# The third chunk's convolution as one matmul per half and shifted products, with new instruction orders

**Trace summary.** How to read it: one execution, slowest core, us unless ns; L and a number is a source line. 1 busy time by engine, 2 the same in 40 slices (tenths; PEclk the granted TensorE clock), 3 DMA queues, 4 the chain that set the end, 5 groups by cost and what they waited for, 6 DMA issues and landing times.

```text
span 246.3 us, 3336 instructions; the slowest of 8 cores (239.7 to 246.3 us)
## 1 busy us (share of the span) xinstructions
PE 194.3 (79%) x764; PEld 123.1 (50%) x764; DVE 187.2 (76%) x602; ACT 164.0 (67%) x311; POOL 146.9 (60%) x115
## 2 busy tenths in 40 slices
PE   8699999499889999569999778631543475799994
...
DVE  1460167978796569989699998399999999997354
ACT  2330455899688599987893689999589565512461
POOL 1000000398209965899996999999999999701000
PEclk9799999869977999959999999975555559999999
...
DMA packets 12863, 40.97 MB, mean 166 GB/s; under 512 B 1638, under 2 KB 2230, under 8 KB 12588
## 3 DMA queue, kind: packets, MB, share of 16 engines
...
## 4 chain that ended last, share of the span: by engine, by line
PE 40%; DVE 16%; POOL 16%; issue 11%; ACT 11%; DMA 3%; ACTq 1%; SPq 0%; POOLq 0%; DVEq 0%
POOL drive L973 15%; PE GRAPH L423 11%; ACT RING L705 5%; PE HS L423 5%; DVE HS L871 4%; DMA xn<-in_x 3%; DVE drive L859 3%; PE GRAPH L571 3%; DVE drive L863 3%; PE SPARE L472 2%; DVE prod L885 2%; PE SPARE L557 2%; PE SPARE L479 2%; ACT L589 2%; PE SPARE L467 2%
## 5 line engine op out<-in xcount | busy, mean ns | idle before, releaser
L973 POOL TENSOR_TENSOR drive<-dtu,b_row 128x1024 f32<-128x1024 f32 (+2 forms) x72 | 139.8, 1969 | 8.2 <-DVE drive L863 5.6
L705 ACT ACTIVATE RING<-after,a_neg 128x512 f32<-128x512 f32 (+2 forms) x140 | 78.5, 591 | 24.1 <-DVE HS L871 20.6
L423 PE MATMUL GRAPH<-adj_sb,xn 128*128 128x512 f32 (+2 forms) x128 | 51.3, 551 | 0.0
L863 DVE SCALAR_TENSOR_TENSOR drive<-RING,drive 128x256 f32<-128x256 f32 (+2 forms) x76 | 38.0, 537 | 7.0 <-ACT RING L705 6.8
L423 PEld LDWEIGHTS GRAPH<-adj_sb,xn 128*128 128x128 f32 x128 | 25.3, 204 | 23.6 <-issue 20.3
L981 POOL TENSOR_TENSOR h_t<-h_t,consts 128x6 f32<-128x6 f32 (+1 forms) x3 | 0.6, 205 | 55.1 <-ACT h_t L638 55.1
L859 DVE SCALAR_TENSOR_TENSOR drive<-RING,drive 128x256 f32<-128x256 f32 (+1 forms) x64 | 29.7, 481 | 3.5 <-ACT RING L705 2.5
L871 DVE TENSOR_TENSOR_SCAN HS<-RING,state,drive 128x128 f32<-128x128 f32 x64 | 27.9, 476 | 0.1
L472 PE MATMUL SPARE<-h_t,w_tap 128*128 128x512 f32 (+1 forms) x48 | 22.1, 617 | 4.5 <-issue 4.5
L542 PE MATMUL SPARE<-x_now,w 128*85 128x128 f32 (+1 forms) x64 | 12.3, 354 | 12.9 <-DVE th L925 9.8
L589 ACT ACT_TABLE_LOAD x14 | 18.0, 1283 | 3.9 <-PE RING L542 2.0
...
## 6 DMA issues: line engine op xcount, KB each, us to landing
...
```

Of the source, the lines that this page charges most:

```text
L423: pe.matmul(GRAPH_OF[k][:, 0:T], xn[:, i, :], src[:, i % PIECE[k], :], start=(i == 0), stop=(i == JT - 1))\
L705: act.activation(bank_[:, 0:T], after[:, b, h, 1:T + 1], ACT.Exp, scale=a_neg[:, h, n:n + 1])\
L863: dve.scalar_tensor_tensor(mine[:, 0:W], bank_[:, 0:W], 1.0, mine[:, 0:W], ALU.mult, ALU.mult, accum_out=into[:, h, n:n + 1]).then_inc(S[" ...
L973: pool.tensor_tensor(drive[:, at % DRIVES, :, 0:T], dtu[:, k % 2, :, 0:T], over(rows[:, row, :].unsqueeze(1), [P, HALVES, T]), ALU.mult)\
```

**Timings so far.**

- time, median of 3 runs: 247.91 us (247.21 to 248.82)
- the profiled execution's own time: 248.12 us
- its span, slowest core (core 0): 246.3 us
- spans of the 8 cores: 239.7 to 246.3 us
- busy PE / DVE / ACT / POOL: 194.3 / 187.2 / 164.0 / 146.9 us
- drive products on POOL (L973): 72, 139.8 us busy, 8.2 us idle before them
- matmuls of the convolution on PE (L472): 48 passes, 22.1 us
- shares of the chain that ended last: PE 40%, DVE 16%, POOL 16%, ACT 11%

**Computes.**

```python
h = relu(adj @ layernorm(x) @ gcn_w + gcn_b)            # adj 2048x2048
h = layernorm(h) * ln_g + ln_b
xc, z = split(h @ w_in)                                 # 256 channels each
xconv = sum(xpad[k:k + L] * conv_w[:, k] for k in range(4)) + conv_b
u = silu(xconv)
dt, B, C = softplus((u @ w_xp)[:, :8] @ w_dt + b_dt), (u @ w_xp)[:, 8:24], (u @ w_xp)[:, 24:]
hst = exp(dt * A) * hst + dt * B * u                    # per row, channel and one of 16 states
y = (hst @ C + u * D_skip) * silu(z)
x = x + y @ w_out
out = x + sum over the top 2 experts of gate * (silu(xn @ w1.T) * (xn @ w3.T)) @ w2.T    # xn = layernorm(x)
```

**Modification.** Chunk 2 joins chunks 0 and 1 in the way of its convolution: `CONV_AFTER` is now `range(3)`, so that its 8 matmuls become 2 over 387 columns, and 2 ScalarE passes and 6 VectorE products (L783) are added; the taps' folded weights are still made, for chunks 3 and 4. ScalarE's first write of u waits for the buffer's last reader two chunks before. The orders of all five engines are new. Of them the lines around chunks 1 and 2, and the start:

```diff
     "sp": """
-        load_cst:0@0 load_x:0-2@0 load_conv:0@0 load_x:3@0 load_cst:1@0 load_adj:0-3@0 load_adj:0-2@1 load_w:0@0
-        load_adj:3-7@1 load_adj:0@2 load_own:0@0 load_ffn:0@0 store_b:0@0 load_b:0-1@0 load_adj:1-2@2 load_b:2@0
-        load_adj:3-7@2 load_adj:0@3 store_b:0@1 load_adj:1@3 load_b:0@1 load_adj:2-3@3 load_b:1@1 load_adj:4@3
...
+        load_x:0@0 load_cst:0-1@0 load_conv:0@0 load_x:1-3@0 load_adj:0-3@0 load_adj:0-2@1 load_w:0@0 load_adj:3-7@1
+        load_own:0@0 load_ffn:0@0 load_adj:0@2 store_b:0@0 load_adj:1-2@2 load_b:0-2@0 load_ffn:1@0 load_adj:3-7@2
+        load_adj:0@3 store_b:0@1 load_adj:1-2@3 load_b:0-2@1 load_adj:3@3 load_b:3@1 load_adj:4-6@3 load_b:4-5@1
...
     "pe": """
-        warm:0-9@0 xt:0@0 warm:10@0 wc:0@0 warm:11-12@0 xt:1-2@0 xw:0-1@0 warm:13@0 xt:3@0 xw:2@0 graph:0@0 xw:3@0
...
-        spread:2-3@0 var:0@1 x:0-1@1 graph:0-4@2 xp:0@1 graph:5-6@2 dt:0@1 graph:7-9@2 dt:1@1 graph:10-15@2 center:0@2
-        var:0@2 spread:0-2@1 graph:0-3@3 spread:3@1 x:0-1@2 own.z:0@0 xp:0@2 graph:4@3 dt:0-1@2 graph:5-15@3
...
+        warm:0-14@0 wc:0@0 xt:0@0 warm:15@0 xt:1-2@0 xw:0@0 xt:3@0 xw:1-2@0 graph:0-8@0 xw:3@0 graph:9-15@0
...
+        graph:11@1 dt:1@0 graph:12-15@1 spread:0-1@0 center:0@1 spread:2@0 var:0@1 spread:3@0 x:0-1@1 graph:0-2@2
+        xp:0@1 graph:3-6@2 dt:0-1@1 graph:7-15@2 center:0@2 var:0@2 spread:0-3@1 graph:0-1@3 x:0-1@2 graph:2-5@3
+        own.z:0@0 xp:0@2 graph:6@3 dt:0-1@2 graph:7-15@3 center:0@3 var:0@3 x:0-1@3 graph:0-1@4 xp:0@3 own.y_skip:0@0
...
     "act": """
...
-        graph_g:0@2 graph_sq:0@2 decay:24-25@0 graph_rows:0@2 decay:26-28@0 graph_h:0@2 decay:29-31@0 decay:0-10@1
-        x:0-1@2 own.z:0@0 decay:11-13@1 abs:0@2 decay:14@1 ew:0@2 decay:15@1 low:0@2 decay:16@1 ln:0@2 abs:1@2 ew:1@2
...
+        decay:25-26@0 graph_g:0@2 decay:27-29@0 graph_sq:0@2 decay:30-31@0 graph_rows:0@2 fade:0@1 decay:0-2@1
+        graph_h:0@2 decay:3-7@1 conv:0@2 decay:8-9@1 conv:1@2 x:0-1@2 own.z:0@0 decay:10-15@1 abs:0@2 decay:16@1
...
     "dve": """
...
-        q:0@1 dt:0@1 q:1@1 after:0@1 dt:1@1 dtu:0-1@1 after:1@1 sum:22-25@0 drive:0@1 graph_norm:0@2 sum:26-27@0
-        drive:1@1 sum:28-31@0 drive:2@1 sum:0-4@1 drive:3@1 sum:5-10@1 xp:0@2 sum:11-14@1 top:0@2 sum:15-16@1 q:0@2
-        dt:0@2 top:1@2 after:0@2 sum:17@1 q:1@2 sum:18-23@1 dt:1@2 dtu:0-1@2 sum:24@1 after:1@2 sum:25-31@1
...
+        q:0@1 dt:0@1 top:1@1 after:0@1 q:1@1 dtu:0@1 dt:1@1 sum:25-27@0 after:1@1 sum:28-29@0 dtu:1@1 sum:30-31@0
+        drive:0@1 graph_norm:0@2 drive:1@1 sum:0-2@1 drive:2-3@1 sum:3-4@1 conv:0-1@2 sum:5-8@1 xp:0@2 sum:9-16@1
+        top:0@2 sum:17@1 q:0@2 dt:0@2 top:1@2 after:0@2 sum:18-20@1 dtu:0@2 sum:21-22@1 q:1@2 sum:23@1 dt:1@2 sum:24@1
+        dtu:1@2 sum:25@1 after:1@2 sum:26-31@1 graph_norm:0@3 sum:0-1@2 scan:0-1@2 sum:2-3@2 scan:2-3@2 own.prod:0@0
...
     "pool": """
-        set:0@0 pad:0@0 pad:0@1 drive:4-15@0 pad:0@2 drive:4-14@1 fade:0@1 drive:15@1 drive:0-1@2 state:0@1 fade:0@2
...
+        set:0@0 pad:0@0 pad:0@1 drive:4-15@0 drive:4@1 pad:0@2 drive:5-12@1 fade:0@1 drive:13-15@1 drive:0-1@2
...
         SETS, ROUTE = 6, 5
-        CONV_AFTER = range(2)
+        CONV_AFTER = range(3)
         VAR_HS = 2
...
                 elif what == "conv":
                     act.wait_ge(S["pe_x"], 2 * k + i + 1)
+                    if k >= 2:
+                        act.wait_ge(S["dve_dtu"], 2 * (k - 2) + i + 1)
                     act.activation(u[:, b, i, 0:T], spare(f"x{i}", k)[:, PRE:PRE + T], ACT.Identity, scale=taps[:, i * TAPS + PRE:i * TAPS + PRE + 1])\
                        .then_inc(S["act_conv"], 1)
```

More of the change, by code:

```diff
@@ L72 @@
     "sp": """
-        load_cst:0@0 load_x:0-2@0 load_conv:0@0 load_x:3@0 load_cst:1@0 load_adj:0-3@0 load_adj:0-2@1 load_w:0@0
-        load_adj:3-7@1 load_adj:0@2 load_own:0@0 load_ffn:0@0 store_b:0@0 load_b:0-1@0 load_adj:1-2@2 load_b:2@0
-        load_adj:3-7@2 load_adj:0@3 store_b:0@1 load_adj:1@3 load_b:0@1 load_adj:2-3@3 load_b:1@1 load_adj:4@3
-        load_b:2@1 load_adj:5-7@3 load_b:3-4@1 load_adj:0@4 store_b:0@2 load_b:5@1 store_c:0@0 load_b:0-2@2 load_c:0@0
-        load_b:3-4@2 load_adj:1-4@4 load_b:5-6@2 load_adj:5@4 load_b:7@2 load_adj:6-7@4 store_b:0@3 load_b:0-4@3
@@ L78 @@
-        load_ffn:1@0 load_b:5-6@3 load_ffn:2-5@0 store_b:0@4 store_c:0@1 load_b:7@3 load_b:0@4 load_ffn:6@0 load_b:1@4
-        load_c:0@1 load_b:2-7@4 store:0@0 store:0@1""",
-    "pe": """
-        warm:0-9@0 xt:0@0 warm:10@0 wc:0@0 warm:11-12@0 xt:1-2@0 xw:0-1@0 warm:13@0 xt:3@0 xw:2@0 graph:0@0 xw:3@0
-        graph:1-12@0 warm:14@0 graph:13-15@0 warm:15@0 graph:0@1 center:0@0 graph:1@1 var:0@0 graph:2@1 tap:0@0
-        graph:3-4@1 x:0-1@0 tap:1@0 graph:5-8@1 xp:0@0 graph:9-10@1 dt:0-1@0 graph:11-15@1 spread:0-1@0 center:0@1
-        spread:2-3@0 var:0@1 x:0-1@1 graph:0-4@2 xp:0@1 graph:5-6@2 dt:0@1 graph:7-9@2 dt:1@1 graph:10-15@2 center:0@2
-        var:0@2 spread:0-2@1 graph:0-3@3 spread:3@1 x:0-1@2 own.z:0@0 xp:0@2 graph:4@3 dt:0-1@2 graph:5-15@3
[L86 to L92, removed]
@@ L93 @@
-    "act": """
[L94 to L97, removed]
-        graph_g:0@2 graph_sq:0@2 decay:24-25@0 graph_rows:0@2 decay:26-28@0 graph_h:0@2 decay:29-31@0 decay:0-10@1
-        x:0-1@2 own.z:0@0 decay:11-13@1 abs:0@2 decay:14@1 ew:0@2 decay:15@1 low:0@2 decay:16@1 ln:0@2 abs:1@2 ew:1@2
[L100 to L108, removed]
@@ L109 @@
-    "dve": """
-        warm:0@0 center:0@0 stats_x:0-2@0 scale_x:0-1@0 stats_x:3@0 scale_x:2-3@0 graph_norm:0@0 conv:0-1@0 xp:0@0
-        fold:0-1@0 top:0-1@0 prep:0@0 q:0@0 dt:0@0 q:1@0 dtu:0@0 dt:1@0 after:0@0 dtu:1@0 after:1@0 drive:0@0 sum:0@0
-        drive:1-2@0 graph_norm:0@1 sum:1-3@0 drive:3@0 sum:4-7@0 conv:0-1@1 sum:8-12@0 xp:0@1 sum:13-21@0 top:0-1@1
-        q:0@1 dt:0@1 q:1@1 after:0@1 dt:1@1 dtu:0-1@1 after:1@1 sum:22-25@0 drive:0@1 graph_norm:0@2 sum:26-27@0
-        drive:1@1 sum:28-31@0 drive:2@1 sum:0-4@1 drive:3@1 sum:5-10@1 xp:0@2 sum:11-14@1 top:0@2 sum:15-16@1 q:0@2
-        dt:0@2 top:1@2 after:0@2 sum:17@1 q:1@2 sum:18-23@1 dt:1@2 dtu:0-1@2 sum:24@1 after:1@2 sum:25-31@1
[L116 to L131, removed]
@@ L132 @@
-    "pool": """
-        set:0@0 pad:0@0 pad:0@1 drive:4-15@0 pad:0@2 drive:4-14@1 fade:0@1 drive:15@1 drive:0-1@2 state:0@1 fade:0@2
[L134 to L138, removed]
+        load_x:0@0 load_cst:0-1@0 load_conv:0@0 load_x:1-3@0 load_adj:0-3@0 load_adj:0-2@1 load_w:0@0 load_adj:3-7@1
@@ new lines @@
+        load_own:0@0 load_ffn:0@0 load_adj:0@2 store_b:0@0 load_adj:1-2@2 load_b:0-2@0 load_ffn:1@0 load_adj:3-7@2
+        load_adj:0@3 store_b:0@1 load_adj:1-2@3 load_b:0-2@1 load_adj:3@3 load_b:3@1 load_adj:4-6@3 load_b:4-5@1
+        store_b:0@2 store_c:0@0 load_adj:7@3 load_adj:0@4 load_b:0-2@2 load_adj:1@4 load_c:0@0 load_b:3-4@2
+        load_adj:2-4@4 load_b:5@2 store_b:0@3 load_b:6-7@2 load_adj:5-7@4 load_b:0-2@3 load_ffn:2@0 load_b:3-4@3
+        load_ffn:3@0 load_b:5-6@3 store_b:0@4 load_b:7@3 load_b:0@4 store_c:0@1 load_ffn:4-5@0 load_b:1@4 load_ffn:6@0
@@ new lines @@
+        load_b:2-3@4 load_c:0@1 load_b:4-7@4 store:0@0 store:0@1""",
+    "pe": """
+        warm:0-14@0 wc:0@0 xt:0@0 warm:15@0 xt:1-2@0 xw:0@0 xt:3@0 xw:1-2@0 graph:0-8@0 xw:3@0 graph:9-15@0
+        graph:0-1@1 center:0@0 tap:0@0 var:0@0 graph:2-5@1 x:0-1@0 graph:6-9@1 tap:1@0 xp:0@0 graph:10@1 dt:0@0
+        graph:11@1 dt:1@0 graph:12-15@1 spread:0-1@0 center:0@1 spread:2@0 var:0@1 spread:3@0 x:0-1@1 graph:0-2@2
+        xp:0@1 graph:3-6@2 dt:0-1@1 graph:7-15@2 center:0@2 var:0@2 spread:0-3@1 graph:0-1@3 x:0-1@2 graph:2-5@3
+        own.z:0@0 xp:0@2 graph:6@3 dt:0-1@2 graph:7-15@3 center:0@3 var:0@3 x:0-1@3 graph:0-1@4 xp:0@3 own.y_skip:0@0
+        graph:2-3@4 dt:0@3 own.y:0@0 graph:4@4 own.y:1@0 dt:1@3 graph:5-15@4 own.y:2@0 center:0@4 var:0@4 own.y:3-5@0
+        x:0@4 own.y:6@0 x:1@4 own.y:7@0 own.z:0@1 xp:0@4 own.w_out:0@0 dt:0@4 own.x_turn:0@0 dt:1@4 own.route:0@0
+        own.up1:0@0 own.up3:0@0 own.y_skip:0@1 own.up1:1@0 own.down:0@0 own.y:0@1 own.up1:2@0 own.up3:1@0 own.y:1@1
+        own.up3:2@0 own.up1:3@0 own.y:2@1 own.up1:4@0 own.y:3-5@1 own.up3:3@0 own.down:1-2@0 own.y:6-7@1 own.up3:4@0
+        own.w_out:0@1 own.up1:5@0 own.down:3@0 own.up3:5@0 own.x_turn:0@1 own.down:4@0 own.route:0@1 own.down:5@0
+        own.up1:0-2@1 own.up3:0-1@1 own.up1:3@1 own.up3:2@1 own.up1:4-5@1 own.down:0@1 own.up3:3-4@1 own.down:1-2@1
+        own.up3:5@1 own.down:3-5@1""",
@@ new lines @@
+    "act": """
+        xt:0@0 wc:0@0 x_rows:0@0 xt:1-3@0 x_rows:1-3@0 graph_g:0@0 graph_sq:0@0 graph_rows:0@0 graph_h:0@0 conv:0-1@0
+        x:0-1@0 a_exp:0@0 abs:0@0 ew:0@0 abs:1@0 ew:1@0 low:0@0 ln:0@0 low:1@0 ln:1@0 graph_g:0@1 graph_sq:0@1
+        decay:0-1@0 graph_rows:0@1 decay:2@0 graph_h:0@1 decay:3-5@0 conv:0@1 decay:6@0 conv:1@1 decay:7-8@0 x:0-1@1
+        decay:9-21@0 abs:0@1 decay:22@0 ew:0@1 decay:23@0 low:0@1 decay:24@0 ln:0@1 abs:1@1 ew:1@1 low:1@1 ln:1@1
```

(12 more changed lines are left out.)

26 lines of the change are left out of this document (added).

**Forecast.** The prediction took GpSimd, with 146.9 us of work and full from 110 us on, to bound the kernel. Its terms, 2.5 + 1 - 1 + 0.4 = 2.9 us won, gave 245.0 us, range 241.3 to 248.8.

**Effect.** Change in run time: +1.5%.

The kernel became slower: 1.0146 of the time before, 95% interval 1.0086 to 1.0207, about 3.6 us of 248. The median of its runs is 252.77 us (250.79 to 256.86), that of the kernel before, beside it, 248.82 us (247.21 to 256.37); the ratio compares runs in one state and leaves out slow ones: the tops of both ranges, and 254.20 us of this kernel, where one die's cores lagged behind the other's at a lower clock.

The account below looks back on a forecast made before the run.

Parts of the forecast that it names:

- GpSimd is full from 110 us on, so time is won only where it stands idle before: GpSimd's drives: idle 8.8 us in 65 to 75 and 2.8 us in 85 to 95, the only time to win.
- 2.5 us from an earlier start of chunk 1's drives: Start of chunk 1's drives: sums first and the drive ahead of the pad end GpSimd's waits, 2.5 us won.
- 1 us from convolving chunk 2 after two adjacency products instead of four: Ahead of chunk 2's convolution: two adjacency products instead of four may bring 1 us more.
- From h_t to u no shorter: 5.4 us and an activation before, about 5.6 after: Chunk 2's convolution: h_t to u takes 5.4 us, then an activation, before; about 5.6 us after.
- the estimated time: TensorE, chunk 2's convolution: 16 passes of 5.43 us become 4, by the ratio about 1.4 us.
- The six products cost about 1 us: VectorE, chunk 2's convolution: 3.75 us of products delay sums that free drive slots, about 1 us lost.
- the way the prediction named as the strongest to end slower: Chunk 1: products hold back sums, GpSimd starves, tail order costs TensorE a little: 250.5 us; slower by over 1% 0.16.
- 0.4 us from the warm-up and the tail: Start and end of the kernel: the warm-up and the tail together counted as 0.4 us won.

Follow-up runs that it names:

- a kernel whose chunk 1 began at 68.4 us: Changed kernel with the store late, chunk 1's sums 5 to 7 before the products, chunk 0's decays 27 to 29 before chunk 2's adjacency read: ratio 1.0173.

**Why the prediction was wrong.**

The forecast was 245.0 us, within 241.3 to 248.8; the kernel took 1.0146 of the time before, some 3.6 us more. The change turned chunk 2's 8 convolution matmuls into 2 with six VectorE products behind them, and reordered every engine's list. (The rows are worked through in five chunks, 0 to 4.) The main cause is not in the convolution: in the new list of SyncE, which issues the transfers, the store of chunk 3's B rows, which waits for chunk 3's projection until 121.0 us, stands ahead of the last two loads of chunk 2's B rows and three adjacency loads, and GpSimd, which multiplies those rows into its drives (dt * u * B), then waits 3.19 and 2.76 us for them on the slowest core. With that store alone put back in its late place the kernel took 1.0048 of the time before instead of 1.0146; with that store alone moved early in the old kernel it took 1.0089. By either test it is about 1 per cent, 2.2 to 2.4 us. The rest of the 1.5 per cent is not traced to one edit, and the gain that was forecast did not come for reasons of its own, below. Drives are counted over all chunks: the 13th is the first of chunk 1 on GpSimd, the 25th the first of chunk 2, the 41st the first of chunk 3; dtu is dt * u, which every drive of a chunk needs.

- **"GpSimd is full from 110 us on, so time is won only where it stands idle before."** This step failed first. The forecast took a full stretch as safe and never followed SyncE's list, though the change rewrote it. In 125 to 140 us GpSimd fell from 13.08 us busy, already not quite full, to 8.91 on the slowest core. The Trainium skill, page "DMA: Bandwidth & Descriptors", section "Anatomy of one DMA — SWDGE (gpsimd) path", says that a wait on a semaphore happens on the sequencer that issues the transfer, before dispatch. For SyncE's list the trace agrees: it issued nothing from 110.5 to 121.0 us while loads that needed no wait for that projection stood behind the store, and with the store moved behind them the same loads were out by 114.5 and 118.1 us.
- **"2.5 us from an earlier start of chunk 1's drives."** The start came even earlier than forecast, 69.0 us against 73.6 (median of the cores), and brought nothing: the 25th drive began 0.9 us later than before. Two things used it up. GpSimd lost the lead again to its own wait of 5.3 us for a VectorE sum, behind the products, and was through with its 24th drive at 98.1 us. And chunk 2's dtu came at 98.8 us against 97.0, so that the last 0.8 us went to the chain adjacency product, norm, h_t (the normed rows), convolution, projection, dtu. In a kernel whose chunk 1 began at 68.4 us, the earliest of all, the same was stronger: a wait of 5.1 us inside chunk 1 (median of the cores), dtu at 101.1 us with GpSimd idle for 1.4 us ahead of it, and 1.0173 of the time before. Part of the chain is VectorE's list: from the projection's read to dtu it takes 13.5 us against 12.9, with 16 sums in it instead of 13. The forecast priced the gap ahead of chunk 1 and not what the next chunk waits for. The Trainium skill, page "Perfetto Trace Analysis", section "Optimization Strategy", advises to find the gaps on the engine being optimized and what ends them. Here the trace shows the gap ahead of chunk 1 and what ended it, as that says, but closing it by 4.6 us gave nothing as long as the wait inside chunk 1 and the chain into chunk 2 stayed.
- **"1 us from convolving chunk 2 after two adjacency products instead of four."** It did not come. The chain is 2.1 us ahead at chunk 1's h_t (43.7 against 45.8 us) and only 0.2 at the end of chunk 2's adjacency product (65.4 against 65.6); the convolution's passes begin at 77.0 us against 76.4 (medians). On TensorE of core 0 of the changed kernel one sees where part of it goes:

```profile
48.25 3.70 PE L425 MATMUL GRAPH<-adj_sb,xn 128*128 128x384 f32 x6
52.42 1.48 PE L481 MATMUL SPARE<-u,weights 128*64 128x384 f32 x4 [0.47 <-ACT u L651]
...
58.06 1.52 PE L486 MATMUL SPARE<-xps,weights 9*128 9x384 f32 x4 [1.39 <-DVE xps L812]
```

  With three adjacency steps instead of five ahead of chunk 1's projection, and both dt matmuls behind four more, TensorE stands 0.47 and 1.39 us; on core 7 of the old kernel those places have no gap. This is read from the trace; no kernel puts these steps back alone.

  The two adjacency steps that were to be saved cost as much as ever, for another reason. Ahead of the convolution on core 7 of the old kernel, and on core 0 of the changed one:

```profile
71.64 3.70 PE L423 MATMUL GRAPH<-adj_sb,xn 128*128 128x512 f32 x8
```

```profile
73.70 3.78 PE L425 MATMUL GRAPH<-adj_sb,xn 128*128 128x512 f32 x4
77.27 2.21 PE L469 MATMUL SPARE<-h_t,weights 128*128 128x387 f32 x4
```

  Four steps (8 passes) took 3.70 us at a granted clock of 1.00 (2.4 GHz), two steps took 3.78 at 0.50 (1.2 GHz). The clock stands at 0.50 from 72 to 79 us there. Over 65 to 85 us it is 0.83 on seven cores of the changed kernel and 0.91 on the eighth; before it was 1.00 on five cores, 0.91 on one and 0.83 on two. On those two of the old kernel the convolution began 7.2 us after h_t instead of 4.2, they began chunk 2's drives at 100.7 and 101.2 us (the others at 95.3 to 99.0), and they were its two slowest. The forecast did not count with the clock. Ahead of the fall TensorE stood still four times, for 0.76, 0.68, 0.55 and 0.45 us; where the old kernel kept 1.00 it stood three times (0.76, 0.67 and 0.55), but on its two slow cores also only three. So what made it fall is not shown.
- **"From h_t to u no shorter: 5.4 us and an activation before, about 5.6 after."** Right in kind. From the convolution's first pass to the projection's read it was 7.7 us (76.4 to 84.1) and is 8.2 (77.05 to 85.26). The 4 passes took the estimated time, 1.46 us, on the one core whose granted clock was back at 1.00 by then; on the other seven, at 0.54 to 0.79, they took 1.85 to 2.71.
- **"The six products cost about 1 us."** They take 3.75 us, as read from chunk 1, and the warned-of starving came: GpSimd waited 5.27 us in chunk 1, and from the 13th drive to the 19th it took 18.2 us against 10.6. That is the way the prediction named as the strongest to end slower, and it ate the early start, but it is not the main cause of the loss. With the convolution of chunk 2 folded into 8 matmuls again and the orders kept the kernel took 1.0268 of the time before, not less; with three sums put ahead of the products (and the store late) it took 1.0082, and 1.0048 with the store late alone, intervals that overlap.
- **"0.4 us from the warm-up and the tail."** The warm-up gave 2.1 us at the first drive and lost it again before chunk 2; the tail is unchanged (32.6 and 32.8 us behind the last drive on the slowest core).

What stays open: the 0.5 per cent that is left with the store late. It fits the 25th drive at 99.7 us against 97.9, where the lower clock ahead of the convolution (0.83 on six cores and 0.91 on two over 65 to 85 us, nearly as in the changed kernel) and VectorE's longer list are candidates, and single waits for chunk 3's rows or dtu; no run isolates any of them.
